# Two attention layers on eight cores: the last block of layer 1 takes its softmax denominators from row sums on ScalarE

### Which function is being tuned?

```python
# x: (4, 256, 64, 64) f32, C = 256, D = 32, N = 4096
# layer 0
q, k = wq @ xf, wk @ xf                    # 32 x N
v = wv @ xf                                # 256 x N
x = gamma0 * (v @ softmax(q.T @ k).T) + xf
# layer 1
f, g, h = wf @ x + bf, wg @ x + bg, wh @ x + bh   # 32 x N each
x0 = h @ softmax(f.T @ g).T                # 32 x N
out = (wv1 @ x0 + bv) * gamma1 + x
```

### What was edited?

The last block of layer 1 (`FULL = (3,)`) gets its denominators as layer 0 does. ScalarE exponentiates each of its 32 row tiles in place and accumulates the sum (`rowsum`), `weights1` and `factor1` turn the sums into an inverse, and `spread1` and `put_factor1` spread it over 128 rows of `r_all`. The rounds of that block hold four key tiles in all four quarters of the array, without ones; its groups have 4, 4, 4, 2 and 2 steps in place of 3, 3, 3, 3, 3 and 1. The GpSimd sums and the VectorE doublings of that block go. At its end `normalise` multiplies the accumulator from PSUM by `r_all`, and the copy into `xs`, `turn_l`, `invert_l` and `spread_l` are left out. `w_o_sb` has four copies of the weights in place of three. A row bank whose tile is summed is free after `rowsum`, no longer after `rowmax`. The row tiles of blocks 1, 2 and 3 are placed in steps 0-6, 6-16 and 17-41 (before 0-8, 7-22 and 24-40).

```diff
-SHARE = (2, 5)
+SHARE = (2, 4)
...
-WROWS = ((0, 9), (7, 23), (24, 41))
+WROWS = ((0, 7), (6, 17), (17, 42))
...
+FULL = (3,)
+FULL_AT = {0: (6, 7, 9, 9), 1: (1, 2, 4, 4), 2: (1, 2, 4, 4), 3: (1, 2, 4, 4)}
...
+    if i in FULL:
+        cuts = [0, 4, 8, 12, SECOND, NW]
...
+def plan_factor1(unit, after):
+    for engine, step, stage in zip(("wact", "wdve", "wtensor", "wact"), FULL_AT[unit - LAYER1],
+                                   ("weights1", "factor1", "spread1", "put_factor1")):
+        plan(engine, after + step, stage, unit)
...
             def row_tile(k):
...
-                if before >= ROWS0:
+                if before >= 0 and SUMMED[before]:
+                    eng.wait_ge(rowsum_ok, summed(before))
+                elif before >= 0:
                     eng.wait_ge(rowmax_ok, before + 1)
...
             def sums1(w, rows):
...
+                wide_by = 4 if i in FULL else 3
+                assert i in FULL or len(sums) == (len(tiles) + 2) // 3
+                for n in range(0, len(tiles), wide_by):
+                    for place, (v, half) in enumerate(tiles[n:n + wide_by]):
                         mm = eng.matmul(acc[place * D:(place + 1) * D, 0, :], h_st[:, (2 * v + half) % KT, :],
...
-                    if n // 3 < len(sums):
+                    if i not in FULL:
                         signal, value, total = sums[n // 3]
...
+            def spread1(unit):
+                take_aux(r1_ok, full_index(unit) + 1)
+                eng.wait_ge(l1_step, 3 * (full_index(unit) + 1))
+                for s in range(SUB):
+                    mm = eng.transpose(aux[:, 0, s * P:(s + 1) * P],
+                                       linv[:, maxima_of(unit), s:s + 1].to_broadcast([P, P]), ident[:, :])
+                mm.then_inc(r1_psum, 1)
...
             for w in range(NOWN * NW):
...
                 if w + AHEAD < NOWN * NW:
                     exps1(w + AHEAD)
+                for _ in WROWS_AT[w]:
+                    if SUMMED[k]:
+                        rowsum(k)
+                    k += 1
...
-            take_sums1(LAYER1 + NOWN - 1)
+            if NOWN - 1 not in FULL:
+                take_sums1(LAYER1 + NOWN - 1)
...
             def normalise(unit):
...
+                if i in FULL:
+                    eng.wait_ge(r1_ok, full_index(unit) + 1)
+                    if i == 0:
+                        eng.wait_ge(xs_ok, 1)
+                    else:
+                        eng.wait_ge(pv1_done, BLOCK_SUMMED[i])
+                    eng.tensor_tensor(x0n[:, :], xs[:, :] if i == 0 else acc[:, 0, :], r_all[:, 0, :], ALU.mult).then_inc(x0_ok, 1)
+                    return
```

More of the change, by code:

```diff
@@ L91, in groups_of @@
 def groups_of(i):
+    if i in FULL:
+        cuts = [0, 4, 8, 12, SECOND, NW]
+        return [list(range(i * NW + a, i * NW + b)) for a, b in zip(cuts, cuts[1:])]
     cuts = {0: [0, 3, 6, 9, SECOND, NW], NOWN - 1: [0, 3, 6, 9, 12, 15, NW]}.get(i, [0, 3, 6, 9, 12, NW])
@@ L102, with paired, xs_taken @@
 FIRST_SUMMED = ENDS[SECOND - 1] + 1
-DOUBLED = [group[2 * d - 2 * (len(group) // 3)] for group in WGROUPS for d in range(len(group) // 3)]
+DOUBLED = [group[2 * d - 2 * (len(group) // 3)] for group in WGROUPS if group[0] // NW not in FULL for d in range(len(group) // 3)]
+PAIRED = [w for w in range(NOWN * NW) if w // NW not in FULL]
+def paired(w):
+    return sum(v <= w for v in PAIRED)
+def xs_taken(i):
+    return sum(b == 0 or b not in FULL for b in range(i + 1))
 def closing_tiles(g):
     last = WGROUPS[g][-1]
+    if last // NW in FULL:
+        return 0 if last % NW == NW - 1 or last == SECOND - 1 else 4
     if last % NW == NW - 1 or last == SECOND - 1:
@@ L167, in parts_of @@
     return NBLK // 2 if unit == NOWN else NBLK
+def plan_factor1(unit, after):
+    for engine, step, stage in zip(("wact", "wdve", "wtensor", "wact"), FULL_AT[unit - LAYER1],
+                                   ("weights1", "factor1", "spread1", "put_factor1")):
+        plan(engine, after + step, stage, unit)
 def plan_maximum(unit, last, layer=""):
     plan(layer + "dve", last, "maximum", unit)
+    if unit - LAYER1 in FULL and unit > LAYER1:
+        plan_factor1(unit, last)
     if unit < LAYER1:
@@ L242 @@
     plan(engine, w, stage, AGAIN)
+if 0 in FULL:
+    plan_factor1(LAYER1, 0)
 plan("wact", SECOND, "take_first", LAYER1)
@@ L247 @@
     unit = LAYER1 + w // NW - 1
-    if unit > LAYER1:
+    if unit > LAYER1 and unit - LAYER1 not in FULL:
         plan("wact", w, "take_sums1", unit)
     for stage, after in zip(("turn_l", "spread_l", "widen0", "widen1"), TAIL_AT[0]):
-        plan("wtensor", w + after, stage, unit)
+        if unit - LAYER1 not in FULL or "widen" in stage:
+            plan("wtensor", w + after - (3 if unit - LAYER1 in FULL and stage == "widen0" else 0), stage, unit)
     for stage, after in zip(("invert_l", "normalise", "finish0", "finish1"), TAIL_AT[1]):
-        plan("wdve", w + after, stage, unit)
+        if unit - LAYER1 not in FULL or stage != "invert_l":
+            plan("wdve", w + (after if unit - LAYER1 not in FULL else after - 3 if stage in ("normalise", "finish0") else after), stage, unit)
 FIRST_ROWS = SUB * NBLK
@@ L278, in rows_before, with summed, first_row @@
     return before, last[2], last[3]
+SUMMED = [unit < LAYER1 or unit - LAYER1 in FULL for unit, s, c in ROWS]
+def summed(k):
+    return sum(SUMMED[:k + 1])
 BEFORE, LAST_ON_ACC, LAST_ON_AUX = rows_before()
 FIRST_ON_ACC = next(k for k in range(len(ROWS)) if 2 in banks_of(k))
+def first_row(unit):
+    return min(k for k, row in enumerate(ROWS) if row[0] == unit)
 def last_row(unit):
@@ L331, in build @@
         negmax = sb("negmax", [P, 4, SUB, NBLK])
-        lpart = sb("lpart", [P, 2, SUB, NBLK])
-        wgt = sb("wgt", [P, 2, SUB, NBLK])
-        wl = sb("wl", [P, 2, SUB, NBLK])
+        lpart = sb("lpart", [P, 4, SUB, NBLK])
+        wgt = sb("wgt", [P, 4, SUB, NBLK])
+        wl = sb("wl", [P, 4, SUB, NBLK])
         nm_parts = sb("nm_parts", [P, 2, SUB, 2])
@@ L339, in build @@
         nm_cols = sb("nm_cols", [P, 2, SUB, KROWS])
-        lsum = sb("lsum", [P, 2, SUB])
-        linv = sb("linv", [P, 2, SUB])
+        lsum = sb("lsum", [P, 4, SUB])
+        linv = sb("linv", [P, 4, SUB])
         ident = sb("ident", [P, P])
@@ L347, in build @@
         w_u = sb("w_u", [P, CT, WU])
-        w_o_sb = sb("w_o_sb", [XROWS, C])
+        w_o_sb = sb("w_o_sb", [P, C])
         ones = sb("ones", [P, D])
@@ L376, in build @@
         l_inv = sb("l_inv", [P, SUB])
-        x0n = sb("x0n", [XROWS, QB])
+        x0n = sb("x0n", [P, QB])
         st, acc_own = psum("st", 2), psum("acc_own", 2)
@@ L428, in build, with ended, full_index, rows_of @@
         decay_psum, lowered = sem("decay_psum"), sem("lowered")
+        wgt1_ok, l1_step, r1_psum, r1_ok = sem("wgt1_ok"), sem("l1_step"), sem("r1_psum"), sem("r1_ok")
         o_psum, o_ok, out_done = sem("o_psum"), sem("o_ok"), sem("out_done")
+        def ended(i):
+            return sum(b not in FULL for b in range(i + 1))
+        def full_index(unit):
+            return FULL.index(unit - LAYER1)
+        def rows_of(i):
+            return P if i in FULL else XROWS
         block = ctx.enter_context(nc.Block())
@@ L569, in _ @@
                                       ALU.subtract).then_inc(lo_ok["pool"], 1)
-            for w in range(NOWN * NW):
+            for w in PAIRED:
                 eng.wait_ge(exp1_ok, w + 1)
[L573 to L576, removed]
+                for v in [v for v in PAIRED if v < w and v % SRING == w % SRING][-1:]:
+                    eng.wait_ge(pv1_done, GROUP_OF[v] + 1)
+                    if v in DOUBLED or v - 1 in DOUBLED:
+                        eng.wait_ge(s4_ok, sum(d < v + 1 for d in DOUBLED))
                 eng.tensor_tensor(s2[:, w % SRING, :], e1[:, w % WRING, 0:QB], e1[:, w % WRING, QB:2 * QB], ALU.add)\
@@ L622, in row_tile @@
                 before = BEFORE[k]
-                if before >= ROWS0:
+                if before >= 0 and SUMMED[before]:
+                    eng.wait_ge(rowsum_ok, summed(before))
+                elif before >= 0:
                     eng.wait_ge(rowmax_ok, before + 1)
-                elif before >= 0:
-                    eng.wait_ge(rowsum_ok, before + 1)
                 layer1 = unit >= LAYER1
@@ L782, in sums1 @@
                 if group[0] % NW == 0 and i:
-                    eng.wait_ge(xs_ok, i)
+                    if i - 1 in FULL and i > 1:
+                        eng.wait_ge(x0_ok, i)
+                    else:
+                        eng.wait_ge(xs_ok, xs_taken(i - 1))
                 opens, closes = group[0] % NW == 0 or group[0] == SECOND, w % NW == NW - 1 or w == SECOND - 1
@@ L786, in sums1 @@
                 after = closing_tiles(g)
-                pairs = [v for v in group if v not in DOUBLED and v - 1 not in DOUBLED]
-                sums = [(s2_ok, v + 1, s2[:, v % SRING, :]) for v in pairs]
```

(92 more changed lines are left out.)

### Where does the old version spend its time?

One profiled execution on the slowest core, in us unless ns is written; L12 is line 12 of the kernel. 1 busy time (PEld: TensorE's weight loads), 2 busy tenths in 40 slices (PEclk: granted clock), 3 DMA queues, 4 the chain that ended last, 5 costly groups with the idle time before them and its releaser, 6 DMA issues.

```text
span 609.6 us, 7855 instructions; the slowest of 8 cores (605.9 to 609.6 us)
## 1 busy us (share of the span) xinstructions
PE 579.8 (95%) x2540; PEld 388.0 (64%) x2540; DVE 465.8 (76%) x772; ACT 459.1 (75%) x992; POOL 410.5 (67%) x337
## 2 busy tenths in 40 slices
PE   7999999999999999999999999999999999999896
PEld 3677677677767777776777777677755434444331
DVE  2888986888897888579889777858779786778342
ACT  2887899999889899988989979856655445455560
POOL 4585999964459586458878635797449545557692
PEclk9999999999999999999999999999999999999997
DMA  8910000000000000000000000000000000000001
GB/s 224 324 68 1 0 1 1 1 0 2 0 1 1 1 2 1 0 2 0 1 1 1 0 2 0 1 1 2 0 2 0 1 1 2 17 18 18 17 18 52
DMA packets 5031, 11.92 MB, mean 20 GB/s; under 512 B 800, under 2 KB 1152, under 8 KB 4480
## 3 DMA queue, kind: packets, MB, share of 16 engines
q1 hardware_dynamic: 4992, 11.44, 5.9%
HBM read 9.34 MB, written 2.10 MB: 19 GB/s over the span
## 4 chain that ended last, share of the span: by engine, by line
PE 74%; DVE 14%; ACT 6%; issue 4%; DMA 2%; SPq 0%; ACTq 0%; DVEq 0%
PE mx L643 12%; PE acc_own L695 8%; PE acc_own L696 8%; PE acc_own L697 8%; DVE negmax L1111 7%; PE st L675 7%; PE rest L793 7%; PE rest L713 4%; PE rest L714 4%; PE acc_own L768 3%; PE st L768 2%; DVE p_hi L1146 2%; ACT mx L946 2%; PE rest L722 2%; DMA x_oth<-in_x 2%
## 5 line engine op out<-in xcount | busy, mean ns | idle before, releaser
L568 POOL TENSOR_TENSOR p_lo<-e_t,p_hi 128x512 fp32r<-128x512 f32 x205 | 268.2, 1326 | 123.1 <-DVE p_hi L1146 64.1
L1111 DVE TENSOR_REDUCE negmax<-mx 128x1 f32<-128x512 f32 (+1 forms) x350 | 240.2, 698 | 83.5 <-PE mx L643 78.3
L981 ACT ACTIVATE e_t<-st 128x512 f32<-128x512 f32 x256 | 154.5, 605 | 29.4 <-PE st L675 28.4
L946 ACT ACTIVATE mx<-mx,negmax 128x512 f32<-128x512 f32 (+1 forms) x222 | 152.4, 687 | 28.2 <-DVE negmax L1111 26.2
L643 PE MATMUL mx<-k_stack,q_stack 96*128 96x512 f32 x342 | 141.7, 426 | 9.7 <-ACT mx L946 5.0
L577 POOL TENSOR_TENSOR s<-e 128x512 f32<-128x512 f32 x64 | 83.7, 1336 | 44.6 <-PE rest L799 44.3
L695 PE MATMUL acc_own<-p_hi,xt_hi 128*128 128x512 f32 x256 | 106.8, 417 | 1.0 <-DVE y L1169 1.0
L675 PE MATMUL st<-q_stack,k_stack 98*128 98x512 f32 x256 | 102.5, 402 | 1.1 <-ACT e_t L981 0.8
L1146 DVE TENSOR_REDUCE p_hi<-e_t 128x512 fp32r<-128x512 f32 x151 | 102.0, 676 | 1.7 <-ACT e_t L981 1.3
L696 PE MATMUL acc_own<-p_hi,xt_lo 128*128 128x512 f32 x256 | 101.0, 394 | 0.0
L643 PEld LDWEIGHTS mx<-k_stack,q_stack 96*128 96x128 f32 x342 | 63.6, 189 | 58.2 <-DVE negmax L1111 21.4
(11 more groups left out here) (145 smaller groups left out, 666.0 us busy)
## 6 DMA issues: line engine op xcount, KB each, us to landing
xt_raw<-in_xt SPq DMA_DIRECT2D x4, 1024.0 KB, 16.7
x_own<-in_x SPq DMA_DIRECT2D x4, 512.0 KB, 9.9
x_oth<-in_x SPq DMA_DIRECT2D x4, 512.0 KB, 10.9
out<-y SPq DMA_DIRECT2D x8, 256.0 KB, 2.4
w_vn_sb<-in_w_vn SPq DMA_DIRECT2D x1, 256.0 KB, 6.3
w_v_sb<-in_w_v SPq DMA_DIRECT2D x1, 256.0 KB, 14.1
w_all_sb<-in_w_all SPq DMA_DIRECT2D x1, 224.0 KB, 3.0
w_fgh_sb<-in_w_fgh SPq DMA_DIRECT2D x1, 96.0 KB, 9.3
```

The source lines that it names most:

```text
L568: eng.tensor_tensor(p_lo[:, t % RING, :], e_t[:, t % RING, :], p_hi[:, t % RING, :].bitcast(F32), ALU.subtract).then_inc(lo_ok["pool"], 1)
L946: eng.activation(row_bank(k), row_bank(k), ACT.Exp, bias=negmax[:, kind, s, c:c + 1], accum_out=lpart[:, kind, s, c:c + 1]).then_inc(rowsu ...
L981: eng.activation(e_t[:, t % RING, :], st[:, t % 2, :], ACT.Exp).then_inc(exp_ok, 1)
L1111: eng.tensor_reduce(negmax[:, maxima_of(unit), s, c:c + 1], row_bank(k), AX.X if unit != NOWN else AX.XY, ALU.max, negate=True)\
```

### What were the times without the change?

| | value |
|---|---|
| median of 3 runs | 611.33 us |
| profiled execution, its own time | 611.81 us |
| its span (slowest core, 1) | 609.6 us |
| spans of the 8 cores | 605.9 to 609.6 us |
| mean granted TensorE clock of the cores | 0.992 to 1.000 |
| PE busy | 579.8 us, 95% |
| PEld busy (weight loads) | 388.0 us, 64% |
| DVE (VectorE) busy | 465.8 us, 76% |
| ACT (ScalarE) busy | 459.1 us, 75% |
| POOL (GpSimd) busy | 410.5 us, 67% |
| one exponential of a wide step, 128x1024 (L1007) | 1.02 us |

### Did it help?

The edit hardly moved the run time (+0.41%).

The changed kernel takes 614.07 us (median of 6 runs, 613.06 to 615.1); the kernel before, timed beside it, takes 611.75 us. The ratio is 1.0041 with a 95% interval of 1.0028 to 1.0053: the change makes the kernel slower by 0.4%. The profiled execution took 613.76 us, with spans of 608.5 to 611.6 us on the eight cores (before 605.9 to 609.6).

The account below looks back on a forecast made before the run. TensorE was taken to set the pace in layer 1's wide steps, with ScalarE becoming the limit in steps 17 to 42. The terms -7 + 5.5 + 4.5 = +3 us led to 614.3 us, range 607.0 to 619.5.

Parts of the forecast that it names:

- The gain at the end: Last block's rounds and end chain: 8 rounds for 11, shorter chain, widening matmuls at full clock; together about 7 us saved.
- ScalarE as the limit in steps 17 to 42: Steps 17 to 42: 32 row sums at 0.90 us make ScalarE the limit, about 56.5 us; the stretch grows by 5.5.
- A dozen row tiles moved into steps 6 to 17: Steps 6 to 17, TensorE and VectorE nearly full: 12 x 0.43 = 5 us, of which 4.5 us counted as loss.
- The sum: Whole kernel: -7 + 5.5 + 4.5 = +3 us, slower; chance of slower by over 0.2% 0.56.
- The way to the other side: Early steps take the dozen in TensorE's waits for 1.5 us, ScalarE packs sums for 3: 608.8 us; chance of faster 0.32.

### Why the prediction of 614.3 us came out near the measured 614.07 us, with two of its steps wrong

The main cause of the measured loss of 2.3 us: in the wide steps 0 to 42 the last block's row sums on ScalarE cost 3.7 us, and the 12 row tiles that were moved ahead to make room for them cost 3.4 us net (5.9 where they went, less 2.5 where they had been). These 7.1 us eat up the 6.9 us that the cheaper rounds and the shorter end give, of which 1.0 is clock won back at the end. On top of that TensorE's clock falls in the crowded early steps on most cores, the slowest among them.

**The gain at the end, forecast as 7 us from fewer rounds, a shorter chain behind the last sums and widening matmuls at full clock: right in the median, 6.9 us.** Steps 42 to 58 went from 26.4 to 24.5 us, the rest from 15.3 to 10.3 us in the median. Behind the last sums the chain has one multiplication in place of a copy, two rounds of transposes, an inverse and a multiplication. Windows of core 0 of the kernel before, from 600 us on (length; TensorE, weight loads, VectorE, ScalarE, GpSimd busy; clock; DMA):

```profile
600.00:603.00 3.00, 2.59 (x4) 0.92 (x4) 1.02 (x2) 0.00 (x0) 0.00 (x0) 0.66 0.00 0
603.00:607.30 4.30, 0.63 (x1) 0.00 (x0) 0.75 (x1) 0.00 (x0) 0.00 (x0) 0.50 0.32 122
```

and of core 0 of the changed one:

```profile
600.00:604.00 4.00, 3.00 (x23) 0.96 (x16) 0.69 (x1) 0.00 (x0) 0.00 (x0) 1.00 0.06 22
604.00:608.70 4.70, 0.93 (x3) 0.10 (x1) 1.50 (x2) 0.00 (x0) 0.00 (x0) 1.00 0.30 112
```

The clock stays at 2.4 GHz through the last matmuls, ahead of which TensorE now waits once, for 1.0 us, in place of three times, for 0.78, 0.37 and 0.93 us. Before, the second pair of widening matmuls took 1.72 us on six cores and 0.87 us on cores 2 and 3, which had the same waits but kept the full clock. So this part of the gain, 1.5 us on the slowest core, was there to be had on six cores of eight only.

**ScalarE as the limit in steps 17 to 42, forecast as +5.5 us: a limit there, but the term mis-sized.** These steps grew by 1.2 us only. With the row tiles placed as in the change but no row sums they take 47.9 us, so the sums cost 3.7 us. With the exponentials of the sums cut to 32 of 512 columns 2.7 us of that went away, so it is mostly ScalarE's time; with sums that read elsewhere, so that the row bank was free right after its maximum, 0.4 us went away, though these sums were 0.05 us slower each. The whole stretch on core 0 of the changed kernel (columns: length; TensorE, weight loads, VectorE, ScalarE, GpSimd busy; clock; DMA):

```profile
522.20:573.80 51.60, 48.13 (x245) 19.66 (x244) 34.98 (x58) 47.39 (x96) 32.27 (x25) 1.00 0.04 16
```

ScalarE is busy for 47.39 of 51.60 us, but not full throughout as the forecast had it. The failed term is the price of a sum. I added its two instructions to 0.90 us, took a wide exponential at 1.02, and put 0.05 us on each instruction for hand-overs. ScalarE's timeline in the changed kernel (core 7; start, duration) shows that the instructions overlap instead:

```profile
540.05 1.04 ACT L1096 ACTIVATE e<-st 128x1024 f32<-128x1024 f32 x1
540.96 0.68 ACT L1017 ACTIVATE mx<-mx,negmax 128x512 f32<-128x512 f32 x1
541.53 0.23 ACT L1017 ACTIVATION_READ_ACCUMULATOR mx<-mx,negmax 128x1 f32 x1
541.62 1.05 ACT L1096 ACTIVATE e<-acc_own 128x1024 f32<-128x1024 f32 x1
```

From start to start the exponential takes 0.91 us and the sum with its read 541.62 - 540.96 = 0.66 us. At these prices 25 exponentials and 32 sums are 44 us, not 54. The Trainium skill, page "ScalarE: Activation LUTs", section "What ACT_TABLE_LOAD costs", says that back-to-back activations overlap by about 93 ns; the trace agrees in kind, with 0.13 us here.

**A dozen row tiles moved into steps 6 to 17, forecast as +4.5 us: too little.** They cost 5.9 us at full clock, with the change and also with the tiles moved in the kernel before and nothing else changed. I priced them by TensorE's duration of 0.43 us and gave them no other price. The chain of the kernel before has, in a place where no bank is waited for,

```profile
500.68 0.47 PE mx L643 x2
```

two tiles in 0.47 us. The page "TensorE: Matmul & The Clock Gate" of the Trainium skill, section "Wait — 56ns, not 53.3ns?", has 215.7 ns from start to start for 512 columns at full clock; the trace comes near it, with about 0.23 us. In a bunch it is VectorE, which takes the maximum of each tile, that sets the pace. TensorE in the changed kernel, core 0 (start, duration, idle before and its releaser):

```profile
484.95 0.98 PE L698 MATMUL mx<-k_stack,q_stack 96*128 96x512 f32 x2
486.13 1.10 PE L698 MATMUL mx<-k_stack,q_stack 96*128 96x512 f32 x2 [0.20 <-DVE negmax L1205]
487.41 1.10 PE L698 MATMUL mx<-k_stack,q_stack 96*128 96x512 f32 x2 [0.18 <-DVE negmax L1205]
```

and VectorE beside it:

```profile
484.68 4.56 DVE L1205 TENSOR_REDUCE negmax<-mx 128x1 f32<-128x512 f32 x7 [0.84 <-PE mx L698]
```

Two tiles go in 486.13 - 484.95 = 1.18 and 487.41 - 486.13 = 1.28 us, 0.59 and 0.64 each, and seven maxima take 4.56 us, 0.65 each: the same pace. With one more short reduction on VectorE ahead of the maxima of block 2, steps 0 to 17 grew from 47.8 to 53.1 us on the fastest core, of which the clock explains at most 3.4 us. Ahead of step 17 the dozen costs 5.9 / 12 = 0.49 us a tile; behind it, without sums on ScalarE, it had cost 2.5 / 12 = 0.21. Left behind step 17 beside the sums it costs 0.48 again: with blocks 1 and 2 placed as before and the change otherwise kept, steps 17 to 42 took 57.4 us in place of 51.6 on a core at full clock.

**The sum, forecast as +3 us:** the two errors, -4.3 and +1.4 us, and a gain of 6.9 in place of 7 leave +0.2 us by the stages. The timed difference is 2.3 us. What was not in the sum is the clock in the early steps. In the kernel before, two of eight cores lost 1 us there; with the change six lose 0.7 to 2.5 us, and the slowest core lost 2.2. The crowding and the clock go together: in the profiled executions of the three kernels with blocks 1 and 2 placed as before, the clock fell in steps 0 to 17 on 6 of 24 cores, and in the four with them moved ahead (leaving out the one with the added reductions) on 24 of 32. Another 0.9 us between the two slowest cores lies ahead of step 0, where the kernels do not differ in what is placed. So the two costs and the gain were there as forecast, while the closeness of the total, 614.3 for 614.07, is luck: an error of -4.3 us was made up by one of +1.4 and by a clock that the forecast did not have in these steps.

**The way to the other side, 608.8 us,** counted on waits in the early steps that would take up the moved tiles for 1.5 us. They cost 5.9: TensorE is drawn busy 5.3 us longer in those steps and waits about 0.6 us longer. Its other half, sums that cost only 3 us on ScalarE, came near: the steps grew by 1.2 us, and the sums by themselves cost 3.7.

### What carries over to other kernels?

Price an instruction by the distance from start to start where its engine runs without a gap, not by its duration: durations overstated a row sum by a third (0.90 for 0.66 us) and a row tile on TensorE by nearly two (0.43 for 0.23). Then ask which engine takes the result, since in a bunch the tiles went at VectorE's 0.64 us. Before moving work to an engine that has room in the average, ask what must be moved away to give each step room: here the displaced work cost about as much, net (3.4 us), as the added work itself (3.7 us). And a shorter tail can pay twice where the clock had fallen in the idle time of the old one, as it had on six of eight cores here.

### What did the runs show of the hardware that I had not expected?

The clock fell in the middle of the kernel, not behind a long idle stretch. On the slowest core the profile shows TensorE busy for 2.72 and 2.61 of 3 us around the fall, with waits of at most 0.5 us for a bank ahead of pairs of tiles, and the granted clock went to 0.50. It did so on six cores, while cores 0 and 4 with the same order of work kept 1.00. With VectorE's maxima made longer this stretch took 53.1 to 59.6 us from core to core, where it took 41.9 or 42.9 before. The page "TensorE: Matmul & The Clock Gate" of the Trainium skill, section "What's actually happening", says that the gate follows how busy TensorE has been recently. The trace agrees in so far as the falls came where TensorE waited again and again for a bank; that these waits set them off was not tested, and nothing here shows why two cores were spared.
